# An eight-layer linear-attention stack with a top-2 expert block: the seam between the two routed in another order, and the last chunk finished by pairs of tiles

### What does this kernel compute?

```python
def _block(x, p):                                   # eight times; N, L, D, F = 2, 2048, 128, 512
    Q = elu(x @ Wq + bq) + 1;  K = elu(x @ Wk + bk) + 1;  v = x @ Wv + bv
    KV = einsum('nsh,nsh->nh', K, v);  Z = 1 / (Q * sum(K) + eps)
    x = _layernorm(gelu((Q * KV * Z) @ Wo + bo) + x, ln1_s, ln1_b)
    h = gelu(x @ Wf1 + bf1)
    return _layernorm(gelu(h @ Wf2 + bf2) + x, ln2_s, ln2_b)
x = _layernorm(x0 + blocks(x0))
g = softmax(layer_norm(h, rn_g, rn_b) @ router_w.T) # h is this x; E, H = 4, 256
top2_w, top2_idx = top_k(g, 2);  top2_w /= sum(top2_w) + eps
hid = relu(layer_norm(einsum('bsd,edh->bseh', h, w1), ln_g, ln_b))
expert_out = einsum('bseh,ehd->bsed', hid, w2)
out = layer_norm(sum over the two experts of expert_out * top2_w, on_g, on_b)
return _layernorm(h + out)
```

### What was edited?

1. In step 32 every engine leaves its usual list behind the first part (`end_of_layers`). The grams of chunk 1 go between the last `feed_out` products, into banks that come free there (`FIRST_GRAM`: `R[0]`, `O[0]`, `R[1]`, `R[0]`), and DVE does their squares while the feed-forward ends. The routing of chunk 1, its standard deviations and the first three products of its first expert column follow at once. Other banks are used for the last centred sums, the standard deviations of chunks 1 and 2, and the mixes of chunk 1.
2. `last_layer_norms` is gone. The norms that are left are spread over the step of chunk 1 in the experts: on ACT `beside_first_chunk`, on PE one variance and one centring behind `turn_z` and one variance ahead of the last `expert_out`, on DVE between the squares, the rest of the first gates (15 of 19) and the mixes. `turn_z` of that step moves from behind m = 1 to behind m = 2, and `add_input` of chunk 3 behind the first squares.
3. Chunk 8 is ended by pairs of tiles: moments on DVE, the power of -1/2 as Ln and Exp on ACT where POOL did it, scaling and adding on DVE where ACT and POOL did it, two stores of 128 KB where there was one of 256 KB. `negate_mean` of chunk 7's sum goes ahead of the mixes of tile 2.

```diff
         def centred(which, u, h):
-            return R[1] if (which, u, h) == (1, UNITS - 1, 1) else CENTRED[which][h]
+            if which == 1 and u == UNITS - 1:
+                return (O[1], CB[0])[h]
+            return CB[0] if (which, u, h) == (1, UNITS - 2, 1) else CENTRED[which][h]
...
+        FIRST_GRAM = (R[0], O[0], R[1], R[0])
+
+        def gram_bank(n, t):
+            return FIRST_GRAM[t] if n == 1 else O[0]
+
+        def std_bank(n):
+            return R[3 - n] if n <= 2 else L[0]
+
+        def mixed_bank(n, t):
+            return R[2] if n == 1 and t % 2 else MIXED[t % 2]
...
-            step(2, 5, False, False, False, True)
...
-            sp.wait_ge(out_stored, 16 * CHUNKS)
+            for q in range(2):
+                sp.wait_ge(last_step[q][1], LAST_SUM_STEPS)
+                sp.dma_start(out[:, (CHUNKS - 1) * TILES + 2 * q:(CHUNKS - 1) * TILES + 2 * q + 2, :],
+                             result[:, par_tile(1, 2 * q).start:par_tile(1, 2 * q).start + 2 * P]
+                             .rearrange("p (t d) -> p t d", t=2)).then_inc(out_stored, 16)
+            sp.wait_ge(out_stored, 16 * (CHUNKS + 1))
...
+            def end_of_layers():
+                normalised(0, 0)
+                gelu_hidden(last, 5)
+                high_x(0, 0)
+                gelu_hidden(last, 6)
+                square(1, last - 1, 1)
+                gelu_hidden(last, 7)
+                gelu_feed(last, 0)
+                gelu_feed(last, 1)
+                nc.scalar.preload_act_table_set("natural_log_exp_and_others")
+                roots_of_hidden(0, 0)
+                normalised(0, 1)
+                rows_of_std(0, 0)
+                high_x(0, 1)
+                log_var(1, last - 1, 1)
+                root(1, last - 1, 1)
...
+            def beside_first_chunk(m):
+
+                if m == 0:
+                    exp_logits(0, 0)
+                if m == 1:
+                    square(1, last, 0)
+                if m == 2:
+                    log_var(1, last, 0)
+                    root(1, last, 0)
+                if m == 3:
+                    square(1, last, 1)
...
+                if (it, k) == (0, 1):
+                    log_var(1, last, 1)
+                    root(1, last, 1)
...
+            def last_root_of(q, which):
+                pair = slice(2 * q, 2 * q + 2)
+                act.wait_ge(last_step[q][which], LAST_MOMENTS)
+                nc.scalar.activation(var_eps[1 + which][:, pair], var[1 + which][:, pair], ACT.Ln,
+                                     bias=moe_eps[:, :]).then_inc(last_log[q][which], 1)
+                act.wait_ge(last_log[q][which], 1)
+                nc.scalar.activation(rstd[1 + which][:, pair], var_eps[1 + which][:, pair], ACT.Exp,
+                                     scale=-0.5).then_inc(last_root[q][which], 1)
+
+            last_root_of(0, 0)
+            last_root_of(0, 1)
+            last_root_of(1, 0)
+            last_root_of(1, 1)
...
+                if which == 1 and u >= UNITS - 2 and (u, h) != (UNITS - 2, 0):
+                    if h == 0:
+                        pe.wait_ge(gelu_done[1], upto(u, 1))
+                    else:
+                        pe.wait_ge(norm_done[1], upto(UNITS - 2, u - (UNITS - 2)))
...
                 if n == 1:
+                    pe.wait_ge(hid_done, hid_upto(UNITS - 1, 1))
+                elif n == 2:
+                    pe.wait_ge(relu_done, HB)
+                elif n == 3:
                     pe.wait_ge(ln_done[1], 2 * UNITS)
-                else:
+                if n > 1:
                     pe.wait_ge(std_rows_done, n - 1)
...
-                    pe.wait_ge(relu_done, last + m - 2)
+                    pe.wait_ge(relu_done, before + m - 2)
                 elif n > 1:
-                    pe.wait_ge(relu_done, last + (-1, 0, -2)[m])
-                elif m == 0:
-                    pe.wait_ge(hid_done, hid_upto(UNITS - 1, 6))
+                    pe.wait_ge(relu_done, before + (-1, 0, -2)[m])
+                    if n == 2 and m == 1:
+                        pe.wait_ge(std_rows_done, 2)
+                    if n == 2 and m == 2:
+                        pe.wait_ge(mix_done, TE)
+                elif m == 2:
+                    pe.wait_ge(std_rows_done, 1)
                 else:
-                    pe.wait_ge(norm_done[1], upto(UNITS - 1, 1))
+                    pe.wait_ge(square_done, (4, 3)[m] * EXPERTS)
                 w = tile(m)
                 c = half(k % 2)
                 nc.tensor.matmul(R[m % 3][:, :], w1_h[:, w], xe_h[:, c], start=True, stop=False)
                 nc.tensor.matmul(R[m % 3][:, :], w1_h[:, w], xe_l[:, c], start=False, stop=False)
                 nc.tensor.matmul(R[m % 3][:, :], w1_l[:, w], xe_h[:, c], start=False, stop=False)
+
+            def expert_hidden(it, k, m):
+                n = upto_chunk(it, k)
+                if n + m > 1:
+                    expert_products(it, k, m)
                 pe.wait_ge(std_rows_done, n)
...
+                    pe.wait_ge(square_done, EXPERTS)
                 elif t == 0:
-                    after(pe, gate_step, (n - 2) * GATE_STEPS + 1)
+                    pe.wait_ge(gate_step, (n - 2) * GATE_STEPS + 1)
                 else:
                     pe.wait_ge(square_done, (n - 1) * TE + t * EXPERTS)
...
-                    pe.wait_ge((gelu_done[1], norm_done[1])[t], upto(UNITS - 1, 1))
+                if n == 1 and t == 0:
+                    pe.wait_ge(norm_done[1], upto(UNITS - 1, 0))
+                if n == 2 and t == 1:
...
+                feed_out(last, 2)
+                turn_x(0, 0)
+                centre(1, last - 1, 1)
+                hidden(last, 7, None)
+                feed_out(last, 3)
+                pe.wait_ge(gram_set, 2)
+                gram(0, 0, 0)
+                turn_z(0, 1)
+                feed_out(last, 4)
+                pe.wait_ge(rw_set, 2)
+                gram(0, 0, 1)
+                feed_out(last, 5)
+                gram(0, 0, 2)
+                feed_out(last, 6)
+                gram(0, 0, 3)
+                feed_out(last, 7)
+                variance(1, last - 1, 1)
+                route(0, 0)
+                centre(1, last, 0)
+                pe.wait_ge(w1_set, 2)
+                pe.wait_ge(b_set, 4)
+                pe.wait_ge(zeros_set, 2)
+                expert_products(0, 0, 0)
+                turn_std(0, 0)
+                turn_x(0, 1)
...
+                    if enters and m == (2 if (it, k) == (0, 1) else 1):
                         turn_z(it, k + 1)
+                    if (it, k) == (0, 1):
+                        if m == 2:
+                            variance(1, last, 0)
+                            centre(1, last, 1)
...
+                    if (it, k) == (0, 1):
+                        variance(1, last, 1)
                     expert_out(it, k - 1, 3)
...
+            def end_of_layers():
+                high(1, last - 1, 0)
+                low_x(0, 0)
+                high_square(1, last - 1, 1)
+                low_square(1, last - 1, 1)
+                weave(squares(0, 0, 0))
+                weave(stats_z(0, 1))
+                weave(squares(0, 0, 1))
+                sum_y(1, last, 0)
+                weave(squares(0, 0, 2))
+                high_y(1, last, 0)
+                weave(squares(0, 0, 3))
+                weave(scale_x(0, 1))
+                low_y(1, last, 0)
+                split_std(0, 0)
+                sum_y(1, last, 1)
+                weave(itertools.islice(first_gating, 4))
+                low_x(0, 1)
+
+            first_gating = gates(0, 0)
...
+                first = (it, k) == (0, 1)
                 gating = gates(it, k) if routes else none
-                if enters:
+                if enters and not first:
                     add_input(it, k + 1)
                 weave(squares(it, k, 0) if routes else none, stats_mix(it, k - 2) if ends else none)
-                weave(squares(it, k, 1) if routes else none, stats_z(it, k + 1) if enters else none)
+                if first:
+                    high_y(1, last, 1)
+                    low_y(1, last, 1)
+                    add_input(it, k + 1)
+                    normalise(1, last - 1, 1)
+                    high(1, last - 1, 1)
+                if first:
+                    weave(squares(it, k, 1))
+                    weave(first_gating, stats_z(it, k + 1))
+                else:
+                    weave(squares(it, k, 1) if routes else none, stats_z(it, k + 1) if enters else none)
                 if ends:
                     negate_mean(MIX, it, k - 2)
+                if first:
+                    normalise(1, last, 0)
+                    high(1, last, 0)
                 weave(squares(it, k, 2) if routes else none, scale_x(it, k + 1) if enters else none)
...
+                if first:
+                    high_square(1, last, 1)
+                    low_square(1, last, 1)
```

(59 more changed lines are left out.)

146 lines of the change are left out of this document (50 added, 96 removed).

### What did one profiled run look like?

How to read it: one execution, slowest core, us unless ns; L and a number is a source line. 1 busy time by engine, 2 the same in 40 slices (tenths; PEclk the granted TensorE clock), 3 DMA queues, 4 the chain that set the end, 5 groups by cost and what they waited for, 6 DMA issues and landing times. The chain is left out here.

```text
span 1029.0 us, 13409 instructions
## 1 busy us (share of the span) xinstructions
PE 954.8 (93%) x3621; PEld 607.2 (59%) x3621; DVE 881.8 (86%) x2312; ACT 825.3 (80%) x1334; POOL 112.3 (11%) x113
## 2 busy tenths in 40 slices
PE   5899999999999999999999999999999779999993
PEld 3555555555555555555555555555555458777772
DVE  6768999999999999999999999999988667888864
ACT  4689999999999999999899999999988644444452
POOL 3100000000000000000000000000001202333332
PEclk9999999999999999999999999999999989999997
DMA  8000000000000000020000000000002000000000
GB/s 334 1 0 1 1 1 0 1 1 1 0 1 1 1 0 1 1 83 0 1 6 2 0 1 1 1 1 0 1 1 82 1 1 1 11 12 11 11 21 21
DMA packets 8184, 15.86 MB, mean 15 GB/s; under 512 B 944, under 2 KB 5424, under 8 KB 7984
## 3 DMA queue, kind: packets, MB, share of 16 engines
q1 hardware_dynamic: 7680, 14.82, 4.0%
q10 hardware_dynamic: 432, 0.20, 0.1%
HBM read 12.92 MB, written 2.10 MB: 15 GB/s over the span
## 5 line engine op out<-in xcount | busy, mean ns | idle before, releaser
L487 ACT ACTIVATE hid<-R,par 128x512 f32<-128x512 f32 x224 | 148.5, 698 | 14.2 <-PE R L713 12.2
L813 PE MATMUL Oa<-hid,wraw 128*128 128x512 f32 x256 | 133.6, 604 | 1.5
L813 PE MATMUL Ob<-hid,wraw 128*128 128x512 f32 x256 | 130.3, 592 | 0.0
L711 PE MATMUL R<-x_h,wf_h 128*128 128x512 f32 x224 | 105.6, 471 | 0.5 <-ACT hid L487 0.5
L711 PE MATMUL R<-xr_h,wqkv_h 128*128 128x512 f32 x160 | 87.5, 547 | 14.1 <-DVE cen L1586 10.2
L468 ACT ACTIVATE rs<-SV,eps_ln 128x512 f32<-128x512 f32 x128 | 88.3, 690 | 7.2 <-PE SV L851 5.1
L1189 DVE SCALAR_TENSOR_TENSOR y<-x,par,y 128x512 f32<-128x512 f32 x120 | 87.4, 747 | 4.3 <-ACT y L496 4.0
L1200 DVE TENSOR_TENSOR y_l<-y,y_h 128x512 fp32r<-128x512 f32 x128 | 87.7, 685 | 1.2
L712 PE MATMUL R<-x_l,wf_h 128*128 128x512 f32 x224 | 87.9, 393 | 0.0
L713 PE MATMUL R<-x_h,wf_l 128*128 128x512 f32 x224 | 87.9, 393 | 0.0
L473 ACT ACTIVATE rs<-rs 128x512 f32<-128x512 f32 x128 | 80.7, 631 | 1.2
(11 more groups left out here) (216 smaller groups left out, 2434.8 us busy)
## 6 DMA issues: line engine op xcount, KB each, us to landing
wraw<-w_dram SPq DMA_DIRECT2D x7, 768.0 KB, 12.1
x<-x_dram SPq DMA_DIRECT2D x8, 256.0 KB, 5.9
Q<-x_dram SPq DMA_DIRECT2D x1, 2048.0 KB, 7.7
out_dram<-reluq SPq DMA_DIRECT2D x8, 256.0 KB, 2.3
wraw<-w_dram SPq DMA_DIRECT2D x2, 512.0 KB, 5.4
wraw<-w_dram SPq DMA_DIRECT2D x1, 576.0 KB, 6.4
wraw<-row_dram SPq DMA_DIRECT2D x1, 512.0 KB, 5.2
wraw<-bias_dram SPq DMA_DIRECT2D x1, 512.0 KB, 6.4
```

Source lines behind the costliest of these rows:

```text
L487: nc.scalar.activation(hid[:, m * CH:(m + 1) * CH], HIDDEN[m][:, :], GELU, bias=param(u // 4, BF1 + m % FB)).then_inc(hid_done, 1)
L711: nc.tensor.matmul(bank, w_h, a_h, start=True, stop=False)
L813: mm = nc.tensor.matmul(O[h][:, :], raw(u // 4, WF2 + j * P, P), hid[:, m * CH:(m + 1) * CH], start=(j == 0), stop=(j == FB - 1))
```

### How long did it take before?

| | us |
|---|---|
| median of the runs (1032.56 to 1033.70) | 1033.63 |
| the profiled execution | 1032.47 |
| its span, first to last instruction | 1029.0 |
| PE busy | 954.8 (93%) |
| DVE busy | 881.8 (86%) |
| ACT busy | 825.3 (80%) |
| POOL busy | 112.3 (11%) |

### What did the forecast say?

The prediction took a chain between layers and experts, and one at the kernel's end, as the bound. -9.5 (seam and first expert step) - 2.5 (last chunk) = -12.0 us gave 1020.5, for the median 1021.6; range 1018.6 to 1027.

### Did it help?

Faster: a run takes 1.4% less time than it did.

The median is 1018.19 us (1017.02 to 1018.72), against 1033.18 for the kernel before beside it: a ratio of 0.9856 (95% interval 0.9842 to 0.987). The forecast was 1021.6 with 1018.6 as its low end. The sign came as told and so, in the main, did the two places; the size did not: the time lies 3.4 us under the forecast and 0.4 under the range.

A forecast was written before the change was run, and what follows sets the result against it.

The forecast's parts named there:

- The chain, not a load: Between layers and experts (the seam), 819.2 to 836.0 us, no engine is full: dependent steps set the time.
- Part 1: Stretch up to the first squares of chunk 2: they start at 824.95 in place of 838.91, 14.0 us earlier.
- unknown (a): Whether PE reaches the first expert step at full clock; at 1.2 GHz DVE feels 1.2 us more.
- Part 2: First expert step, from first squares to next `add_input`: 8.5 us added on DVE, 3.8 filling waits; 4.4 us longer.
- Part 3: Last chunk, ended by pairs: the last result ends at 1023.7 in place of 1026.27, 2.5 us gained.
- A: Rival: the first expert step swallows half the gain and pairs bring 1; 5.7 us worse, near 1027.5; chance 0.17.
- B: Rival: PE stays at 1.2 GHz through the first expert step, about 18 us more, total 1039.6; chance 0.03.
- -9.5: Seam and first expert step, Part 1 and Part 2 together: -14.0 + 4.4 = -9.6 us, taken as -9.5.
- C: Rival: the first gram still waits until the last gelu, so routing starts where it did; 1032 to 1034; chance 0.03.
- D: Rival: more gain than counted if steps of unequal ends pull together, down to 1018; chance 0.05.

The follow-up runs named there:

- before_filled: The kernel before with 29 products that nobody reads, written to a free bank where PE waits between layers and experts; 1029.47 us, ratio 0.9972.
- negate_later: The changed kernel with `negate_mean` of chunk 7's sum behind the mixes of tile 2 and not ahead of them; 1018.1 us, ratio 0.9863.
- before_again: The kernel before, unchanged, measured and profiled once more; 1032.71 us, ratio 0.9999.
- the second measurement: The changed kernel, unchanged, run again beside the kernel before; 1018.79 us, ratio 0.9874.
- after: The changed kernel in its first measurement and profile; 1018.19 us, ratio 0.9856.

### Why was the prediction wrong, and what of it was right?

- **The chain, not a load, bounds the seam: right.** In `before_filled` PE is busy 19.35 us from 819 to 840 where it was 14.91, and the kernel is 2.7 us faster.
- **Part 1: right in mechanism, 0.7 short** (-13.3 against -14.0). Squares of chunk 1 at 812.04 against 811.65, rows of std at 822.58 against 821.85, squares of chunk 2 at 826.12 against 824.95; 0.5 of each difference is that this execution reached the turn of chunk 1's x at 808.51 and not 808.04. The 0.7 is the low clock that stood as unknown (a), at 1.2: the three profiles with full clock take 16.9 us from the turn to the squares of chunk 2, which is the forecast's 824.95 - 808.04. The wait of the cast for POOL, which no term had (1 us, of which 0.4 arrives at the squares), was covered by terms taken a little too long.
- **Part 2: right.** +3.7 against +4.4; the waits of 1.12 and 1.66 us that were to stay did stay to the hundredth, and the 2.06 was filled. In sum 3.8 us of waits were filled, as told; so the added work took 7.5 us and not 8.5, which is where the 0.7 lies. Later steps were shifted whole (22.9 us each, the last 23.2, before and after).
- **Part 3: mis-sized.** -3.3 against -2.5 on DVE, and 0.5 more by the rows for the smaller store, which stood only as a bound. In the terms: mixes with moments 1.93 (2.1), root 0.6 (0.65), mixes with scalings 1.92 (2.0), moments of both pairs 1.8 (2.0, because independent small operations start 0.07 us apart). The two roots and the scalings behind them (1.15 and 1.2) became a wait of 0.48, the first pair's result of 0.51 and scalings of 1.17: the first result covers the second root. No one term was far off; nearly all were up to 0.2 too long. The two ACT rows that the prediction gave for a fixed cost of each instruction (0.31 and 0.69) are different functions, and the longer one reads PSUM; rows of DVE show it better, 0.15 us over 128x2 against 0.34 over 128x128. The early `negate_mean` was charged 1.2 us as a pure wait: it costs 1.13, but it also lets ACT start its copy sooner, and in `negate_later`, without it, the ending is 0.4 us longer by its rows and the same by the median.
- **The step that failed is the sum's anchor.** -12.0 was set against one profiled execution and carried to the median by adding 1.16. In the prediction's own terms it is the line "against the profiled execution's own 1032.47 (span 1029.0, 3.47 around it)", with every duration of the old seam taken from that execution. It had a span of 1029.0 where the median of 47 others is 1030.5, which its rare 3.47 us outside the span hid. In medians the change is 1032.5 to 1018.2, that is -14.3, and all of it within the span (1030.5 to 1016.2). The 2.3 us beyond -12.0 are 1.5 of a longer old span, 0.8 and 0.5 of part 3, less 0.5 at the start and in the later steps. That the 1.5 lie in the seam is shown in one long execution (`before_again`: 1.9 of its 2.4 us above 1029.0 lie between the first and last `add_input`), for the median it is an inference. The other 1.1 us of the 3.4 are the base: 1033.63 was the median of three runs, 1032.5 that of 47. That the time fell outside the range at all is a matter of 0.4 us; the second measurement fell inside.
- **Behind it, one reading.** The 0.76 of the earlier trace rows was taken as a sign of waits, and the clock as a risk to the new order alone (unknown a, rivals A and B). It was above all a cost of the old order, 2.7 us at the median, that varies from execution to execution; the change removes most of it with the waits (0.7 us are left in half of the profiles). The agreement of -9.5 with -9.5 was luck: an old seam in which the clock cost 2.5, and a new one in which it cost 0.7. The reading that the level was back within some 5 us was wrong in the profile itself, where it returns at 832. The sentence of the Trainium skill that the prediction quoted (TensorE: Matmul & The Clock Gate, section "What's actually happening": activity releases the throttle) speaks for a gain by denser work; the prediction drew from it only a cost of the new waits.
- **Rivals.** A didn't come: the clock of 827.3 to 849.3 was 0.99 in after, and DVE waited nowhere over 2 us for PE in the first expert step. B and C fell by the same rows. D (below 1018.6, 0.05) is what happened; its reason there, steps of unequal ends pulling together, wasn't it, as the later steps kept their length. D deserved more: a time outside the span of 3.47 and one profile only were grounds for doubt on both sides.
- **Its signs.** PE busy over 13 us from 819 to 836 (14.28), the fourth chunk's `add_input` near 850.7 (851.23), the last mixes' end near 1007.3 (1007.28) and the last result's end near 1014.2 (1013.98) came. Of the signs of being wrong one came by its letter, ACT's roots waiting over 1 us for DVE (3.66 and 2.62 us). It was a bad sign: the sum itself has ACT idle while DVE scales and takes moments, and DVE's waits for ACT were 0.60 at most.

### What carries over to other kernels?

A stretch in which the matmul engine waits and its granted clock is below one can cost twice, as the old seam did: the wait, and the slower work behind it, which differs between executions. When a change fills such a stretch, count both, and read the span and clock of several executions before a sum is set against one. The same goes for an experiment: one profile at full clock doesn't show that the edit brought it, when profiles without the edit have it too. A wait that is moved has to be moved in thought with what is queued behind its result on the next engine: taking 1.13 us from DVE gave nothing until ACT's order was changed too. Where time can't be filled with work, products into a free bank are a cheap test of what the clock costs, and in the old kernel they were also a gain.
